# Alternating row and column comparisons, and a reordered opening, in a graph network kernel

### Which function is being tuned?

```python
def _layernorm(x, axis=-1, eps=1e-05):
    m = jnp.mean(x, axis=axis, keepdims=True)
    v = jnp.var(x, axis=axis, keepdims=True)
    return (x - m) / jnp.sqrt(v + eps)

def _L0_gnn_ref(h, weight, w_comp, bias, edge_norm, src, dst, etype):
    coeff = w_comp[etype]
    h_src = h[src]
    msg_b = jnp.einsum('ei,bio->ebo', h_src, weight)
    msg = jnp.einsum('ebo,eb->eo', msg_b, coeff)
    msg = msg * edge_norm[:, None]
    agg = jax.ops.segment_sum(msg, dst, num_segments=N)
    return jax.nn.relu(agg + bias)

def _sage_conv(x, src, dst, W_l, b_l, W_r):
    msg = x[src]
    agg = jax.ops.segment_sum(msg, dst, num_segments=N_NODES)
    cnt = jax.ops.segment_sum(jnp.ones((src.shape[0],), x.dtype), dst, num_segments=N_NODES)
    mean = agg / jnp.maximum(cnt, 1.0)[:, None]
    return mean @ W_l + b_l + x @ W_r

h = jnp.maximum(_layernorm(x, axis=-1), 0.0)
x = x + _L0_gnn_ref(h, weight, w_comp, bias, edge_weight, src, dst, edge_type_32)
h = jnp.maximum(_layernorm(x, axis=-1), 0.0)
hidden = jax.nn.relu(_sage_conv(h, src, dst, W1_l, b1, W1_r))
x = x + _sage_conv(hidden, src, dst, W2_l, b2, W2_r)
```

### What was edited?

In the loop, the three row comparisons of a window no longer come ahead of its three column comparisons: they alternate, row, column, row, column, with the block's pieces in front of the column comparisons as before.

In the opening, the nodes lie over 128 partitions (48 to each, and a rest) in place of 125. VectorE works on the thresholds and the node norm before the keys, the norm's squares go to ScalarE in two halves, its square root is asked for ahead of the Sign activations, and the table is stored from within them. The edge weights' load waits for the sources'; the first types are loaded later. GpSimd gathers the rows of two groups ahead of the rows of keys.

```diff
-    XP = 125
-    XN = N // XP
+    XN = N // P
+    XREST = N - XN * P
+    KEYS_AFTER = 2
+    XH = (XN + 2) // 2
@@ sync
             for dram, tile, s in ((dst, dst_rows, s_dst), (src, src_rows, s_src), (weight_e, wgt_rows, s_wgt)):
+                if s is s_wgt:
+                    sp.wait_ge(s_src, 48)
...
-            sp.wait_ge(types_stored, 32)
-            load_types(0)
...
             sp.dma_start(base_bc[:, :], meta_dram[0:1, :].to_broadcast([P, GALL])).then_inc(meta_back, 16)
+            sp.wait_ge(types_stored, 32)
+            load_types(0)
@@ gpsimd
-            pool.wait_ge(tile_cnt_ready, 1)
-            pool.wait_ge(keys_stored, 16)
-            for c in range(WC):
-                pool.indirect_dma_start(
-                    key_rows[:, c, :], None, keys_dram,
...
-            pool.wait_ge(table_stored, 16)
+            pool.wait_ge(table_stored, 32)
             pool.wait_ge(tiles_stored, 32)
...
-            gathers(0, idx_ready)
+            for u in range(KEYS_AFTER):
+                gather_group(0, idx_ready, 0, u)
+            pool.wait_ge(tile_cnt_ready, 1)
+            pool.wait_ge(keys_stored, 16)
+            for c in range(WC):
+                pool.indirect_dma_start(
+                    key_rows[:, c, :], None, keys_dram,
...
+            for u in range(KEYS_AFTER, U):
+                gather_group(0, idx_ready, 0, u)
+            with pool.Fori(1, STEPS) as it:
+                for u in range(U):
+                    gather_group(0, idx_ready, it, u)
@@ scalar
-            for n in range(8):
+            for n in range(4):
+                copy_cols(n)
...
+            for h in range(2):
+                js = slice(h * XH, min(NBLK, (h + 1) * XH))
+                act.wait_ge(mid_ready, h + 1)
+                act.activation(xc[:, js, :], norm_mid[:, js, :], ACT.Square).then_inc(squared, 1)
+            for n in range(4, 8):
+                copy_cols(n)
+            act.wait_ge(var_ready, 1)
+            act.activation(stat[:, 3, 0:NBLK], stat[:, 2, 0:NBLK], ACT.Sqrt).then_inc(std_ready, 1)
             act.wait_ge(thr_ready, 1)
             act.wait_ge(tile_high_back, 16)
             for c in range(WC):
-                if c == WC - 2:
-
-                    act.wait_ge(var_ready, 1)
-                    act.activation(stat[0:XP, 3, :], stat[0:XP, 2, :], ACT.Sqrt).then_inc(std_ready, 1)
-
+                if c == 3:
+                    act.wait_ge(table_rows_ready, 1)
+                    act.dma_start(tables[0][0:P * XN, :].rearrange("(p j) d -> p j d", p=P),
+                                  xc[:, 0:XN, :]).then_inc(table_stored, 16)
+                    act.dma_start(tables[0][P * XN:N, :], xc[0:XREST, XN, :]).then_inc(table_stored, 16)
...
-            act.dma_start(tables[0].rearrange("(p j) d -> p j d", p=XP), xc[0:XP, :, :]).then_inc(table_stored, 16)
@@ vector
             dve.nop().then_inc(rows_cast, 1)
+            dve.wait_ge(pool_consts, POOL_CONSTS)
+            link(dve.tensor_copy(thr[:, 0, :], thr_i[:, :]))
...
+            link(dve.tensor_reduce(st[:, 0, :], xa, axis=AX, op=ALU.add))
+            link(dve.tensor_scalar(st[:, 0, :], st[:, 0, :], 1.0 / D, None, ALU.mult))
+            for js in halves:
+                mean = st[:, 0, js].unsqueeze(2).to_broadcast([P, js.stop - js.start, D])
+                dve.tensor_tensor(norm_mid[:, js, :], xa[:, js, :], mean, ALU.subtract).then_inc(mid_ready, 1)
...
             dve.scalar_tensor_tensor(out=keys_all[:, :, :, 0], in0=dst_rows_f, scalar=float(NBLK), in1=blk_of,
                                      op0=ALU.mult, op1=ALU.add)
...
+            for h, js in enumerate(halves):
+                dve.wait_ge(squared, h + 1)
+                link(dve.tensor_reduce(st[:, 1, js], xc[:, js, :], axis=AX, op=ALU.add))
+            dve.tensor_scalar(st[:, 2, :], st[:, 1, :], 1.0 / D, EPS, ALU.mult, ALU.add).then_inc(var_ready, 1)
...
-            dve.wait_ge(s_xa, 16)
-            link(norm(xa, norm_mid, xc[0:XP, :, :], XP, XN, 1, link))
-            dve.nop().then_inc(table_rows_ready, 1)
@@ window_hots
+                b = bass.ds(dve.snap(blk, min_val=0, max_val=NBLK - 2), 1)
                 dve.wait_ge(win_mm, it * WPS + (2 * u + j + 1))
                 for v in range(WVIS):
                     dve.tensor_scalar(row_hot[:, j, v, :], iota_l[:, :], keys[:, 2 * u + j, v, 1:2], None,
                                       ALU.is_equal)
-                if j == 0:
-                    dve.wait_ge(key_rel_ready, it * U + (u + 1))
-                b = bass.ds(dve.snap(blk, min_val=0, max_val=NBLK - 2), 1)
-                for v in range(WVIS):
+                    if (j, v) == (0, 0):
+                        dve.wait_ge(key_rel_ready, it * U + (u + 1))
                     if (u, j) == (1, 1) and v < 2:
                         blk_layer(v, it, 0, b)
                     if (u, j, v) == (3, 1, 1):
```

More of the change, by code:

```diff
@@ L75, in gnn_kernel @@
     HROW = 112
-    assert XP * XN == N and NR * TPG == P and D == 64 and WP * WC == NW and NW * WD == NBLK * P
+    assert XN + 1 == NBLK and 0 < XREST < P and NR * TPG == P and D == 64 and WP * WC == NW and NW * WD == NBLK * P
     assert CH * HDST == 512 and TRIPS * NBUF == FULLC and RESTH > 0
@@ L181, in gnn_kernel @@
         rows_flat = rows[:, :, :, :].rearrange("p u t d -> p (u t d)")
-        blk_of_i = rows_flat[:, 2 * P:2 * P + TALL].bitcast(i32)
+        blk_of_i = arena_cols[:, 0:TALL].bitcast(i32)
         tiles_t = rows_flat[0:BLK, 0:2 * P].rearrange("p (k t) -> p k t", k=2)
         key_rows = arena_rows[0:WP, 0:WC * SUB * 2].rearrange("p (c f) -> p c f", f=SUB * 2)
-        norm_mid = arena_rows[0:XP, 0:XN * D].rearrange("p (j d) -> p j d", d=D)
+        norm_mid = arena_rows[:, 0:NBLK * D].rearrange("p (j d) -> p j d", d=D)
         xb = arena_rows[:, 0:NBLK * D].rearrange("p (b d) -> p b d", d=D)
@@ L202, in gnn_kernel @@
             "p (b c) -> p b c", c=H3W)
-        node_rows_a = sb("node_rows_a", [P, XN, D], f32)
-        xa = node_rows_a[0:XP, :, :]
+        node_rows_a = sb("node_rows_a", [P, XN + 2, D], f32)
+        xa = node_rows_a[:, 0:NBLK, :]
         g_rows = node_rows_a[:, 0:NBLK, :]
@@ L209, in gnn_kernel @@
             "p (k t) -> p k t", k=2)
-        xc = sb("xc", [P, XN, D], f32)
+        xc = sb("xc", [P, NBLK, D], f32)
         right1 = xc[:, 0:NBLK, 0:HID]
@@ L233, in gnn_kernel @@
         nodes_i = sb("nodes_i", [1, STEPS - 2], i32)
-        stat = sb("stat", [P, 4, XN], f32)
+        stat = sb("stat", [P, 4, NBLK], f32)
         recip_cnt = sb("recip_cnt", [P, NBLK], f32)
@@ L257, in gnn_kernel @@
         s_xa = sem("s_xa")
+        mid_ready = sem("mid_ready")
+        squared = sem("squared")
         s_comp = sem("s_comp")
@@ L564, in _ @@
             pool.memset(acc[:, 1, :], 0.0).then_inc(pool_consts, 1)
-            pool.wait_ge(tile_cnt_ready, 1)
-            pool.wait_ge(keys_stored, 16)
-            for c in range(WC):
-                pool.indirect_dma_start(
-                    key_rows[:, c, :], None, keys_dram,
-                    bass.IndirectOffsetOnAxis(ap=tile_cnt_i[0:WP, c:c + 1].bitcast(u32), axis=0),
-                ).then_inc(key_rows_in, 16)
-            pool.wait_ge(table_stored, 16)
+            pool.wait_ge(table_stored, 32)
             pool.wait_ge(tiles_stored, 32)
@@ L589, in gathers @@
                         gather_group(k, ready, it, u)
-            gathers(0, idx_ready)
+            for u in range(KEYS_AFTER):
[5 more added lines that the diff above has]
+                    key_rows[:, c, :], None, keys_dram,
+                    bass.IndirectOffsetOnAxis(ap=tile_cnt_i[0:WP, c:c + 1].bitcast(u32), axis=0),
+                ).then_inc(key_rows_in, 16)
+            for u in range(KEYS_AFTER, U):
[3 more added lines that the diff above has]
+                    gather_group(0, idx_ready, it, u)
             pool.wait_ge(fault_known, 1)
@@ L595, in _ @@
                 for k in (1, 2):
-                    pool.wait_ge(table_stored, 32 * k + 16)
+                    pool.wait_ge(table_stored, 32 * k + 32)
                     gathers(k, idx_ready_sage)
@@ L601, in _ @@
         def _(act):
-            act.dma_start(xa, x.rearrange("(p j) d -> p j d", p=XP)).then_inc(s_xa, 16)
+            act.dma_start(xa[:, 0:XN, :], x[0:P * XN, :].rearrange("(p j) d -> p j d", p=P)).then_inc(s_xa, 16)
             act.wait_ge(s_pad, 4)
+            act.dma_start(xa[0:XREST, XN, :], x[P * XN:N, :]).then_inc(s_xa, 16)
             for t in range(TPG):
@@ L618, in _, with copy_cols @@
             act.sem_inc(early_read, 1)
-            for n in range(8):
+            act.wait_ge(pool_consts, POOL_CONSTS)
+            act.activation(stat[:, 3, 0:1], eps[:, 0:1], ACT.Sqrt)
+            def copy_cols(n):
                 tile = src_cols if n < 4 else wgt_cols
@@ L624, in _ @@
                 act.activation(tile[:, q:q + w], ps[:, n % 6, 0:w], ACT.Copy).then_inc(cols_copied, 1)
-            act.wait_ge(cols_copied, 8)
```

(34 more changed lines are left out.)

### What does the profiler show before the change?

One profiled execution on the slowest core, in us unless ns is written; L12 is line 12 of the kernel. 1 busy time (PEld: TensorE's weight loads), 2 busy tenths in 40 slices (PEclk: granted clock), 3 DMA queues, 4 the chain that ended last, 5 costly groups with the idle time before them and its releaser, 6 DMA issues.

```text
span 2388.9 us, 64765 instructions
## 1 busy us (share of the span) xinstructions
PE 1735.7 (73%) x16490; PEld 1134.1 (47%) x16491; DVE 1573.6 (66%) x7261; ACT 1871.9 (78%) x3221; POOL 1554.6 (65%) x1598
## 2 busy tenths in 40 slices
PE   1377777777767676777767777777777777769999
PEld 1244444444444444444444444444444444456665
DVE  6677677777777777777777777777777777733200
ACT  3389989898989899898989898999989898921000
POOL 1777777777777777777777777777777777700000
PEclk8566676676676767676676666767667676669999
DMA  5322232323222222322222222222232323358284
GB/s 146 102 61 61 60 67 59 68 59 68 59 59 67 59 60 59 67 59 68 60 67 59 64 62 60 63 62 61 60 68 59 67 60 68 58 138 305 74 297 166
DMA packets 301458, 196.20 MB, mean 82 GB/s; under 512 B 182769, under 2 KB 247705, under 8 KB 300925
## 3 DMA queue, kind: packets, MB, share of 16 engines
q1 hardware_dynamic: 242679, 136.61, 20.1%
q0 software_dynamic: 50512, 52.28, 11.8%
q10 hardware_dynamic: 8000, 5.00, 0.7%
HBM read 145.31 MB, written 49.20 MB: 81 GB/s over the span
## 4 chain that ended last, share of the span: by engine, by line
PE 53%; issue 16%; DVE 12%; ACT 11%; DVEq 4%; DMA 1%; SPq 1%; ACTq 1%; POOL 0%; POOLq 0%
PE ps L1323 21%; PE ps L1373 12%; PE ps L1451 9%; ACT arena_win L705 9%; PE ps L1340 8%; DVE arena_win L1046 4%; DVE arena_win L1032 2%; PE ps L1349 2%; DVEq L1069 1%; DVEq L1068 1%; DVE wts L943 1%; ACT edge_rows_f L667 1%; PE ps L1461 1%; PE ps L1363 1%; PE ps L1484 1%
## 5 line engine op out<-in xcount | busy, mean ns | idle before, releaser
L581 POOL DMA_INDIRECT rows<-table,idx x1568 | 1536.6, 980 | 483.4 <-issue 462.4
L702 ACT ACTIVATE edge_rows_f<-ps 128x392 fp8e4<-128x392 f32 x784 | 1477.9, 1885 | 209.9 <-PE ps L1323 180.5
L1323 PE MATMUL ps<-arena_win 128*128 128x392 bf16 x2352 | 752.3, 446 | 415.5 <-ACT arena_win L705 328.0
L1032 DVE TENSOR_SCALAR arena_win<-iota_l,keys 128x128 bf16<-128x128 f16 x2352 | 473.0, 283 | 311.7 <-PE ps L1323 308.6
L1046 DVE TENSOR_SCALAR arena_win<-iota_q,key_rel 128x392 bf16<-128x392 f16 x2352 | 660.1, 324 | 0.0
L705 ACT ACTIVATE arena_win<-ps,neg_exact 128x392 bf16<-128x392 f32 x784 | 651.1, 830 | 0.0
L1323 PEld LDWEIGHTS ps<-arena_win 128*128 128x128 bf16 x2352 | 206.5, 116 | 640.7 <-ACT arena_win L705 439.3
L1340 PEld LDWEIGHTS ps<-wts,rows 128*64 128x64 f32 x6272 | 303.6, 187 | 198.3 <-issue 194.1
L1373 PEld LDWEIGHTS ps<-edge_rows_f,arena_rows 128*97 128x97 bf16 x4802 | 348.9, 165 | 33.3 <-issue 16.9
L1340 PE MATMUL ps<-wts,rows 128*64 128x48 f32 x6272 | 360.8, 276 | 0.0
L1373 PE MATMUL ps<-edge_rows_f,arena_rows 128*97 128x64 fp8e4 x4802 | 341.8, 239 | 0.0
(11 more groups left out here) (175 smaller groups left out, 1126.4 us busy)
## 6 DMA issues: line engine op xcount, KB each, us to landing
a_dram<-edge_rows_f SPq DMA_DIRECT2D x101, 392.0 KB
types<-types_dram SPq DMA_DIRECT2D x204, 128.0 KB
rows<-table,idx POOLq DMA_INDIRECT x1568
keys<-keys_dram SPq DMA_DIRECT2D x784, 3.0 KB
arena_cols<-a_dram SPq DMA_DIRECT2D x4, 3136.0 KB, 10.4
acc<-a_dram SPq DMA_DIRECT2D x4, 3136.0 KB, 10.7
arena_coef<-a_dram SPq DMA_DIRECT2D x4, 3136.0 KB, 10.6
early_dram<-edge_rows_f SPq DMA_DIRECT2D x101, 28.0 KB
```

The lines of the kernel that those rows point to most:

```text
L581: pool.indirect_dma_start(rows[:, u, t, :], None, tables[k], bass.IndirectOffsetOnAxis(ap=idx[:, u, t:t + 1].bitcast(u32), axis=0),).then_ ...
L702: act.activation(a_half[:, s // HW, :, (s % HW) * WD:(s % HW + 1) * WD].rearrange("p b d -> p d b"), win.rearrange("p (d b) -> p d b", b=N ...
L1032: dve.tensor_scalar(row_hot[:, j, v, :], iota_l[:, :], keys[:, 2 * u + j, v, 1:2], None, ALU.is_equal)
L1323: ins = pe.matmul(ps[:, 3 + j, 0:WCOL], row_hot[:, j, v, :], col_hot[:, j, v, :], start=v == 0, stop=v == WVIS - 1)
```

### How fast was the old version?

| | |
|---|---|
| median of 3 runs | 2389.19 us (2381.44 to 2393.1) |
| the profiled execution, its own time | 2391.1 us |
| its span in the trace | 2388.9 us |
| busy: TensorE matmul, VectorE, ScalarE, GpSimd | 1735.7, 1573.6, 1871.9, 1554.6 us |
| chain that ended last, by engine | PE 53%, issue 16%, DVE 12%, ACT 11% |

### What did the forecast say?

The prediction took the change to act in the opening and at the turn of each of the 49 steps, on VectorE's way to the step's end: 2389 + 6 + 10 = 2405 us, range 2380 to 2424.

### Did it help?

Slower: a run takes 0.59% more time than it did.

| | before | after |
|---|---|---|
| median | 2389.19 us (2381.06 to 2393.1, 9 runs) | 2400.53 us (2393.67 to 2411.96, 9 runs) |
| ratio | 1 | 1.0059, 95% interval 1.0036 to 1.0082 |
| span of the profiled execution | 2388.9 us | 2396.9 us |

The change makes the kernel slower by 0.6%. The profiled executions lie 8.0 us apart, and three stretches make that up. The opening is shorter by 2.6 us (first window product at 93.12 in place of 95.73). From there to the last products of gathered rows the loop is longer by 13.9 us (94.2 to 2108.4 after, 96.8 to 2097.1 before: 2014.2 against 2000.3). What follows is shorter by 3.3 us (288.5 against 291.8).

What follows compares the result with a forecast made beforehand.

Steps and rivals of the forecast that it cites:

- The loop's term: Window where the block split begins: two row comparisons move behind VectorE's wait, about 0.33 us; 0.2 us a step, 10 us.
- The opening's term: Before the loop: eight row gathers ahead of the key-row gathers take 10 us; the loop starts some 6 us later.
- The way to the other side: GpSimd's row gathers in the loop: if they set the pace, all ends some 9 us sooner, 2380 us; over 0.5% faster 0.15.

### Why was the prediction right, and where it was not?

**The main cause.** The kernel is slower because VectorE comes later to the weights of each step's last group. From the start of the block split to the end of those weights it takes 4.28 us before and 4.59 after, a mean of 45 steps; the step grows by as much, from 40.96 to 41.28 us. Putting two extra row comparisons of 128 columns there, in the kernel with the new opening and rows first in every window, nothing alternating, gave 4.60 us, a step of 41.26 us and 1.0067 times the kernel before, against 1.0059 for the change. With the old opening and the alternation alone it was 1.0044, with the new opening alone 0.9984. So it is the order of the comparisons, and it acts as delay on VectorE at this place. The trace shows why this place counts: in every one of these steps, in the kernel before, the kernel after and nine variants, the branch to the next step begins 0.64 to 0.65 us after those weights end, while VectorE still has a mean of 0.86 us or more of work to do. A lower clock of TensorE is not the reason: over these steps its granted clock was 0.68 of full speed before and 0.72 after.

**The loop's term: the right place, too small, and not linear.** The prediction saw that in the window where the split begins three row comparisons had run ahead of VectorE's wait for TensorE, that two of them come behind that wait in the new order, 0.33 us, and put 0.2 us a step, 10 us in all, on that. The two comparisons did move, but alternating in that window alone adds only 0.14 us ahead of the weights, since 0.20 us of the moved work falls where VectorE stood idle; alternating in the others adds 0.13 us, and everywhere together 0.34 us against rows first in the same opening. The wait itself grew (mean 0.98 to 1.33 us), but stayed at 1.22 us with that window's rows put first again, so these two comparisons alone don't set it. The step rose by 0.32 us, and the loop, from first to last products, by 13.9 us. The step of the reasoning that failed is that a delay on VectorE's way lengthens the step by itself: alternating in this one window left the step at 40.92 us, and putting the rows first again in this one window alone took all of the loss away (40.94 us).

**What was given back.** A delay of some 0.15 us ahead of these weights is taken up by the step. Three kernels had one: alternating at the split's window alone, alternating in all others, and one extra comparison. Their way to the weights was 4.38 to 4.40 us in place of 4.25, their step 40.92 to 40.94 us in place of 40.96. With the extra comparison the part of the step ahead of the split was 0.10 us shorter (31.46 to 31.36) and the part behind the weights 0.09 us (5.25 to 5.16). With two extra comparisons the part ahead of the split was 31.48 again and the step 0.30 us longer than with none: from one to two, 0.20 us more ahead of the weights made 0.34 us more of step, a jump. From two to three, 0.19 us more made 0.16 us in the profiled executions, and 11 us, 0.22 us a step, by the medians. Why the first 0.15 us come back is not settled. TensorE's granted clock goes up and down within each step, and where it does so moves between kernels; that this gives the time back was argued, and a test of it, with delay behind the weights, did not reach the path.

**The opening's term: the wrong sign.** The prediction put the loop's start 6 us later, since eight row gathers go ahead of the key rows. They did cost what was thought: the counts of tiles were there at 48.7 us and the key rows' first gather at 59.67, 11 us later. But destinations were ready for VectorE at 11.39 us in place of 21.77, the table landed 8.0 us after its store was issued (39.61 to 47.61) where the first gather had stood waiting until 17.7 us after (56.41 to 74.08), and the first count followed the last key-row fetch by 2.7 us (68.31 to 70.99) in place of 6.1 (67.38 to 73.51). In all the loop began 2.6 us earlier, and the opening alone made the kernel 0.16% faster. The prediction had the table and the counts both near 60 us, where they came at 47.6 and 48.7: the term left out is the 10.4 us by which the first edge data came sooner.

**The way to the other side.** The prediction feared that GpSimd's gathers, almost without rest, set the loop's pace, and that starting them sooner would make all end sooner. They began 26.5 us sooner and ended 6.7 us sooner (2080.6 against 2087.3 for the last start), and the last products were 11.3 us later. GpSimd didn't set the pace: its lead over the products at the loop's end grew from 9.8 to 27.8 us.

**The total.** 2405 us was forecast, 2400.53 measured. In the profiled executions, -2.6 (opening) + 13.9 (loop) - 3.3 (the dense passes, where the granted clock was 0.82 against 0.69 in one stretch of 25 us) = 8.0 us. The last of these comes without the change too: of the eleven kernels profiled, six took 288.0 to 288.9 us behind the last products and five 291.2 to 292.6, and rows came first everywhere in kernels of both groups. The forecast's +6 and +10 erred in opposite directions, so that the sum came within 5 us is in part luck.

### What carries over to other kernels?

Independent work that stands ahead of a wait on another engine can be free; moved behind it, it lies on the way of whatever comes next, here with 0.14 us of its 0.33. Find what the step's end really waits for before pricing a delay: two extra comparisons cost 0.3 us a step ahead of the last weights and nothing one window later. And do not expect the parts of a small delay to add up: with one extra comparison the kernel took 0.9997 of the time before, and a second added 17 us, so measure the sum.

### What did the runs show of the hardware?

In this loop the turn to VectorE's next step is counted from its last wait that still holds, not from VectorE's last instruction. In the program that wait, for the weights of the last group, stands behind the last window's comparisons and ahead of the coefficients, the last addition and the branch. The branch is a row of VectorE's sequencer, here in one step of the kernel after and of the kernel with two more comparisons behind the weights:

```profile
L1108 DVEq COMPARE_BRANCH  x1: 56/56/56, 537.5 to 537.5; - x1
```

```profile
L1112 DVEq COMPARE_BRANCH  x1: 56/56/56, 536.5 to 536.5; - x1
```

Both begin some 0.6 us after the weights' end (536.88 and 535.89), while VectorE works on to 538.37 and 537.70. Over 45 steps of each of the eleven kernels the branch followed the weights by 0.64 to 0.65 us, and VectorE worked for a mean of 0.86 to 1.23 us beyond its start. So with no, one and two comparisons added behind the last weights VectorE is seen idle for 3.65, 3.43 and 3.27 us ahead of the next step, while from the weights to the next step it was 5.25, 5.09 and 5.15 us. The Trainium skill, "Advanced Engine Details and Errata", section "Sequencer and Instruction Queues", says that the sequencer reads on and queues engine instructions, eight deep for VectorE on this chip; the trace agrees in that the branch began while up to 1.2 us of VectorE's work was still to come, and no row shows the depth.

The table's store took 8.0 us from issue to the gather that it released with 128 partitions (1,536.0 KB, and a rest of 26.5 KB in a store of its own); with 125 (1,562.5 KB) the first gather stood idle until 17.7 us after the issue. DMA traffic while it moved, before and then after; the last three numbers are the granted clock, the mean busy share of the 16 DMA engines and GB/s:

```profile
68.50:70.50 2.00, 0.00 (x0) 0.00 (x0) 1.92 (x4) 0.00 (x0) 0.00 (x0) 0.50 0.48 180
```

```profile
41.50:42.50 1.00, 0.00 (x0) 0.00 (x0) 0.00 (x0) 1.00 (x2) 0.00 (x0) 0.50 1.01 418
```

The Trainium skill, "DMA: Bandwidth & Descriptors", section "Why a DMA increments its semaphore by 16 and not by 1", says that such a transfer is split over the largest number of DMA engines, up to 16, that divides the slowest dimension of both its source and its destination; worked out from that, an estimate, 125 partitions use five engines and 128 use sixteen. The trace agrees in direction; no row shows which engines moved it, and before the change the key rows were fetched beside it, so the share of the partitions alone wasn't measured.

TensorE's granted clock switches within a step of this loop, and the place where it does can stay from step to step or wander. Windows of 5 us, each begun 6 us behind the start of a step, three consecutive steps of the kernel with one extra comparison ahead of the weights, and then of the kernel after; the third number from the right is the granted clock:

```profile
712.08:717.08 5.00, 5.00 (x48) 3.88 (x48) 3.47 (x19) 3.90 (x7) 3.78 (x5) 0.50 0.51 112
753.07:758.07 5.00, 5.00 (x48) 3.87 (x48) 3.48 (x19) 3.92 (x7) 3.78 (x5) 0.50 0.49 109
793.96:798.96 5.00, 5.00 (x48) 3.89 (x48) 3.49 (x19) 3.92 (x7) 3.78 (x5) 0.50 0.48 109
```

```profile
714.42:719.42 5.00, 5.00 (x49) 3.96 (x48) 3.62 (x18) 3.91 (x8) 3.78 (x5) 0.50 0.52 118
757.29:762.29 5.00, 4.59 (x77) 3.86 (x75) 4.85 (x23) 5.00 (x11) 3.04 (x5) 0.96 0.58 126
797.33:802.33 5.00, 4.92 (x74) 4.18 (x73) 4.43 (x22) 4.88 (x10) 3.78 (x5) 0.87 0.55 125
```

At 0.50 (1.2 GHz) 48 or 49 matmul instructions fit, at 0.87 and 0.96, most of the time at 2.4 GHz, 74 and 77. The mean step was 40.88 to 40.96 us in all seven kernels whose way to the last weights was 4.40 us or less, whether their steps were alike or went 39.5, 40.8, 42.4 us in turn, and 41.26 us or more in the four others. What holds the seven there is open.
